# Slot rounds of a two-layer decoder: squares between the Tanhs, the state summed on GpSimd, three rounds written out

**Profile.** How to read it: one execution, slowest core, us unless ns; L and a number is a source line. 1 busy time by engine, 2 the same in 40 slices (tenths; PEclk the granted TensorE clock), 3 DMA queues, 4 the chain that set the end, 5 groups by cost and what they waited for, 6 DMA issues and landing times.

```text
span 1012.9 us, 17800 instructions
## 1 busy us (share of the span) xinstructions
PE 846.1 (84%) x7042; PEld 435.4 (43%) x7045; DVE 688.3 (68%) x1544; ACT 551.3 (54%) x798; POOL 370.9 (37%) x399
## 2 busy tenths in 40 slices
PE   2699999998878887999987799989899869797645
PEld 1255555555544445556655234333333323343324
DVE  4777777775555548788897777677777724545687
ACT  3255655555555544544553465647566557567444
POOL 2334334441333543200010556555656540220344
PEclk9799999999999989999999799999999988898857
DMA  8000000001000000000000000000000000000001
GB/s 281 21 1 2 1 1 2 2 1 48 1 1 2 1 1 2 1 1 2 1 1 1 1 2 1 1 1 2 1 1 2 2 1 1 0 0 0 1 1 42
DMA packets 3903, 10.94 MB, mean 11 GB/s; under 512 B 1110, under 2 KB 1622, under 8 KB 3491
## 3 DMA queue, kind: packets, MB, share of 16 engines
q1 hardware_dynamic: 3824, 9.83, 3.0%
HBM read 8.78 MB, written 1.05 MB: 10 GB/s over the span
## 4 chain that ended last, share of the span: by engine, by line
PE 62%; DVE 19%; ACT 8%; POOL 5%; issue 4%; DMA 1%; SPq 0%; POOLq 0%; ACTq 0%; DVEq 0%
PE sum_bank L1556 13%; PE ring_bank L1474 10%; PE pair_bank L1339 9%; PE pair_bank L1507 6%; DVE Mneg L1043 6%; PE ring_bank L1339 5%; PE sum_bank L1339 4%; PE sel_bank L1339 4%; ACT probs L688 2%; POOL ex L488 2%; DVE stats L910 2%; PE ring_bank L1565 2%; POOL probs L555 1%; PE pair_bank L1683 1%; PE pair_bank L1686 1%
## 5 line engine op out<-in xcount | busy, mean ns | idle before, releaser
L1043 DVE TENSOR_REDUCE Mneg<-ring_bank 128x1 f16<-128x512 f32 (+3 forms) x576 | 312.5, 576 | 105.3 <-PE ring_bank L1474 60.0
L688 ACT ACTIVATE probs<-pair_bank 128x1024 f32<-128x1024 f32 (+2 forms) x256 | 240.5, 970 | 128.5 <-PE pair_bank L1507 52.9
L503 POOL TENSOR_TENSOR probs<-Kf,c 128x2048 f16<-128x2048 f16 (+1 forms) x32 | 68.8, 2151 | 190.4 <-DVE Kf L1034 119.1
L547 POOL TENSOR_TENSOR diag<-probs,seen 128x256 f32<-128x256 f32 x128 | 92.7, 728 | 95.3 <-ACT probs L688 94.2
L1474 PE MATMUL ring_bank<-stage,Qr 128*128 128x512 f16 x256 | 96.0, 396 | 29.2 <-DVE Mneg L1043 21.7
L1474 PE MATMUL ring_bank<-probs,Qr 128*128 128x77 f16 (+4 forms) x512 | 98.8, 255 | 21.9 <-DVE Mneg L1043 13.2
L1556 PE MATMUL sum_bank<-probs,Vone 128*9 128x128 f32 (+4 forms) x1024 | 91.2, 439 | 8.4 <-ACT probs L688 6.7
L480 POOL TENSOR_TENSOR rstd<-rstd,half 128x4 f32<-128x4 f32 x24 | 24.3, 1012 | 167.3 <-DVE rstd L922 167.0
L1507 PE MATMUL pair_bank<-Qf,stage 128*128 128x512 f16 x256 | 76.5, 383 | 0.5 <-ACT probs L688 0.5
L743 ACT ACTIVATE probs<-pair_bank 128x512 f32<-128x512 f32 x72 | 42.7, 594 | 62.5 <-PE pair_bank L1339 62.4
L1507 PE MATMUL pair_bank<-Qf,probs 128*128 128x512 f16 (+4 forms) x320 | 74.7, 321 | 0.5 <-ACT probs L688 0.5
(11 more groups left out here) (272 smaller groups left out, 1696.4 us busy)
## 6 DMA issues: line engine op xcount, KB each, us to landing
stage<-w_split_dram SPq DMA_DIRECT2D x1, 2304.0 KB, 15.2
w<-w_down_dram SPq DMA_DIRECT2D x1, 1152.0 KB, 5.2
x<-x_in_dram SPq DMA_DIRECT2D x4, 256.0 KB, 3.5
out_dram<-x SPq DMA_DIRECT2D x4, 256.0 KB, 2.1
c<-k_dram SPq DMA_DIRECT2D x1, 641.0 KB, 6.7
diag<-pen_in_dram SPq DMA_DIRECT2D x1, 616.0 KB
w<-penT_in_dram SPq DMA_DIRECT2D x1, 616.0 KB
we<-w_slots_dram SPq DMA_DIRECT2D x1, 576.0 KB, 16.1
```

The lines of the kernel that those rows point to most:

```text
L503: nc.gpsimd.tensor_tensor(alone_of(n)[:, :, 0:kw], Kf[:, n % 2, 0:kw].unsqueeze(1).to_broadcast([P, GH, kw]), c16[:, K_HEAD:K_HEAD + GH].u ...
L547: nc.gpsimd.tensor_tensor(diag[:, u], probs[:, u].rearrange("p (r c) -> p r c", r=2)[:, :, k * P:(k + 1) * P], seen[:].unsqueeze(1).to_bro ...
L688: nc.scalar.activation(probs[:parts, (i * units + u) % slots].rearrange("p (a b) -> p a b", a=2)[:, :, 0:width], pair[:, :, 0:width], ACT. ...
L1043: last_part = nc.vector.tensor_reduce(Mneg[:, i % 2, t:t + tiles, 32 * g + M_ROW], bank[:, c:c + tiles * w].rearrange("p (t k) -> p t k", ...
```

**Starting point.**

| what | value |
|---|---|
| time, median of 3 runs | 1015.69 us (1014.3 to 1021.5) |
| profiled execution, its own time | 1014.74 us |
| its span | 1012.9 us |
| busy PE / DVE / ACT / POOL, us | 846.1 / 688.3 / 551.3 / 370.9 |
| first round, 838.1 to 877.8: busy PE / DVE / ACT / POOL, us | 34.33 / 20.20 / 25.59 / 7.33 |
| second round, 877.8 to 917.3: the same | 34.15 / 20.16 / 25.70 / 7.30 |
| third round, 917.3 to 956.8: the same | 34.09 / 21.55 / 25.12 / 7.30 |
| granted TensorE clock in the three rounds | 0.93 / 0.89 / 0.93 |

**Reference program.**

```python
for _ in range(NUM_ITERS):          # 3
    sn = rmsnorm(slots, slot_norm_w)
    q = jnp.einsum('bkd,ed->bke', sn, Wq)
    scores = jnp.einsum('bkd,bmd->bkm', q, k_proj) * scale
    attn = jax.nn.softmax(scores, axis=-2)
    attn = attn / (jnp.sum(attn, axis=-1, keepdims=True) + EPS)
    updates = jnp.einsum('bkm,bmd->bkd', attn, v_proj)
    slots = gru_cell(updates, slots, gru_wi, gru_wh, gru_bi, gru_bh)
# gru_cell: r, z = sigmoid(...), n = tanh(inn + r * hn)
#           return (1.0 - z) * n + z * h
```

**Modification.** The four batches' new state is now summed by GpSimd, behind all its other work of the round, and VectorE's order at a round's end is rewritten. Squares of the next round's state stand between the Tanhs of this round, that of batch b - 1 behind the Tanh of batch b; the fourth one comes behind the next round's table load and first power. Before the first round the squares of batches 0 to 2 and their sums are taken ahead of it, the first two ahead of the last transposed sums of the late attention, and the table load stands ahead of the last batch's normalisation. All loops over rounds are written out.

```diff
@@ GpSimd
-            with pool.Fori(0, ROUNDS) as it:
+            for it in range(ROUNDS):
+                n0 = it * B + 1
                 for b in range(B):
...
+                for b in range(B):
+                    pool.wait_ge(sm["e_zh"], n0 + b)
+                    pool.wait_ge(sm["e_k"], n0 + b)
+                    nc.gpsimd.tensor_tensor(hT[:, b], reset[:, b], work[:, b], ALU.add).then_inc(sm["e_h"], 1)
@@ ScalarE
+            def square(n, b):
+                act.wait_ge(sm["e_h"], n)
+                nc.scalar.activation(work[:, b], hT[:, b], ACT.Square).then_inc(sm["e_sq"], 1)
...
-                act.wait_ge(sm["pv_done"], PV_CREDIT + sums_before(3 * GROUPS))
-                with act.Fori(0, ROUNDS) as it:
-                    nc.scalar.preload_act_table_set("natural_log_exp_and_others")
-                    n0 = it * B + 1
-                    for b in range(B):
-                        act.wait_ge(sm["e_h"], n0 + b)
-                        nc.scalar.activation(work[:, b], hT[:, b], ACT.Square).then_inc(sm["e_sq"], 1)
-                    powers(n0, P, "e_ms", "e_ln", "e_rs", -0.5, 1.0 / D)
+                for it in range(ROUNDS):
+                    n0 = it * B + 1
+                    if it:
+                        nc.scalar.preload_act_table_set("natural_log_exp_and_others")
+                    for b in range(B):
+                        power(n0 + b, b, P, "e_ms", "e_ln", "e_rs", -0.5, 1.0 / D)
+                        if b == 0:
+                            square(n0 + 3, 3)
...
                         nc.scalar.activation(reset[:, b], reset[:, b], ACT.Tanh, bias=vec[:, V_BI + 2:V_BI + 3])\
                             .then_inc(sm["e_tn"], 1)
+                        if b and it + 1 < ROUNDS:
+                            square(n0 + B + b - 1, b - 1)
...
             for n in range(LATE, 3 * GROUPS):
                 step(n)
+            act.wait_ge(sm["pv_done"], PV_CREDIT + sums_before(3 * GROUPS) - 1)
+            square(1, 0)
+            square(2, 1)
             take_sums(3 * GROUPS - 1)
+            nc.scalar.preload_act_table_set("natural_log_exp_and_others")
             normal("slots", B - 1)
+            square(3, 2)
             slots()
@@ VectorE
-                    for k in range(B + 1):
...
-                            nc.vector.tensor_tensor(hT[:, b], reset[:, b], work[:, b], ALU.add).then_inc(sm["e_h"], 1)
+                    def candidate(b):
+                        dve.wait_ge(sm["e_n"], n0 + b)
+                        nc.vector.scalar_tensor_tensor(out=reset[:, b], in0=side_bank(b), scalar=vec[:, V_BH + 2:V_BH + 3],
+                                                       in1=reset[:, b], op0=ALU.add, op1=ALU.mult).then_inc(sm["e_a"], 1)
+                        dve.wait_ge(sm["e_a"], n0 + b)
+                        nc.vector.tensor_tensor(reset[:, b], slot_bank(b), reset[:, b], ALU.add).then_inc(sm["e_c"], 1)
+                    def kept(b):
+                        dve.wait_ge(sm["e_tn"], n0 + b)
+                        dve.wait_ge(sm["e_1z"], n0 + b)
+                        nc.vector.tensor_tensor(reset[:, b], reset[:, b], update[:, b], ALU.mult).then_inc(sm["e_k"], 1)
+                    for b in range(B):
+                        candidate(b)
+                        if b:
+                            kept(b - 1)
+                    kept(B - 1)
@@ TensorE
+                def mean_square(n, b):
+                    pe.wait_ge(sm["e_sq"], n)
+                    products(slot_bank(b), [(ones[:], work[:, b])], sm["e_ms"])
                 pe.wait_ge(sm["qfin_done"], 3 * GROUPS)
+                mean_square(1, 0)
+                mean_square(2, 1)
+                turn_sums(3 * GROUPS - 1)
                 bring(("tokens", "slots", 2))
                 bring(("tokens", "slots", 3))
+                mean_square(3, 2)
...
                         products(side_bank(b)[0:C], [(kq[:, b * C:(b + 1) * C], hT[:, b])], sm["e_s"])
-                        pe.wait_ge(sm["e_sq"], n0 + b)
-                        products(slot_bank(b), [(ones[:], work[:, b])], sm["e_ms"])
+                        if it or b == 3:
+                            mean_square(n0 + b, b)
...
-            turn_sums(3 * GROUPS - 1)
             slots()
```

More of the change, by code:

```diff
@@ L612, in _ @@
             root("slots", B - 1)
-            with pool.Fori(0, ROUNDS) as it:
+            for it in range(ROUNDS):
+                n0 = it * B + 1
                 for b in range(B):
-                    pool.wait_ge(sm["e_gz"], it * B + 1 + b)
-                    nc.gpsimd.tensor_tensor(work[:, b], hT[:, b], update[:, b], ALU.mult)\
-                        .then_inc(sm["e_zh"], 1)
+                    pool.wait_ge(sm["e_gz"], n0 + b)
+                    nc.gpsimd.tensor_tensor(work[:, b], hT[:, b], update[:, b], ALU.mult).then_inc(sm["e_zh"], 1)
                     nc.gpsimd.tensor_scalar(update[:, b], update[:, b], -1.0, 1.0, ALU.mult, ALU.add)\
                         .then_inc(sm["e_1z"], 1)
+                for b in range(B):
+                    pool.wait_ge(sm["e_zh"], n0 + b)
+                    pool.wait_ge(sm["e_k"], n0 + b)
+                    nc.gpsimd.tensor_tensor(hT[:, b], reset[:, b], work[:, b], ALU.add).then_inc(sm["e_h"], 1)
             quantised()
@@ L761, in moe, with power @@
                 high(B - 1, EXPERTS - 1)
+            def square(n, b):
+                act.wait_ge(sm["e_h"], n)
+                nc.scalar.activation(work[:, b], hT[:, b], ACT.Square).then_inc(sm["e_sq"], 1)
             def slots():
-                def powers(n0, parts, ready, logged, done, exponent, scale):
-                    for b in range(B):
[L768 to L774, removed]
-                act.wait_ge(sm["pv_done"], PV_CREDIT + sums_before(3 * GROUPS))
-                with act.Fori(0, ROUNDS) as it:
-                    nc.scalar.preload_act_table_set("natural_log_exp_and_others")
-                    n0 = it * B + 1
-                    for b in range(B):
-                        act.wait_ge(sm["e_h"], n0 + b)
-                        nc.scalar.activation(work[:, b], hT[:, b], ACT.Square).then_inc(sm["e_sq"], 1)
-                    powers(n0, P, "e_ms", "e_ln", "e_rs", -0.5, 1.0 / D)
+                def power(n, b, parts, ready, logged, done, exponent, scale):
+                    act.wait_ge(sm[ready], n)
+                    nc.scalar.activation(work[0:parts, b], slot_bank(b)[0:parts], ACT.Ln, scale=scale,
+                                         bias=eps_vec[0:parts]).then_inc(sm[logged], 1)
+                    act.wait_ge(sm[logged], n)
+                    nc.scalar.activation(work[0:parts, b], work[0:parts, b], ACT.Exp, scale=exponent)\
+                        .then_inc(sm[done], 1)
+                for it in range(ROUNDS):
+                    n0 = it * B + 1
+                    if it:
+                        nc.scalar.preload_act_table_set("natural_log_exp_and_others")
+                    for b in range(B):
+                        power(n0 + b, b, P, "e_ms", "e_ln", "e_rs", -0.5, 1.0 / D)
+                        if b == 0:
+                            square(n0 + 3, 3)
                     for b in range(B):
@@ L788, in slots @@
                                              accum_out=esum[:, b:b + 1]).then_inc(sm["e_exp"], 1)
-                    powers(n0, C, "e_ur", "e_dl", "e_rt", -1.0, 1.0)
+                    for b in range(B):
+                        power(n0 + b, b, C, "e_ur", "e_dl", "e_rt", -1.0, 1.0)
                     for b in range(B):
@@ L1180, in slots @@
                     .then_inc(sm["slot_b"], 1)
-                with dve.Fori(0, ROUNDS) as it:
+                for it in range(ROUNDS):
                     n0 = it * B + 1
@@ L1664, in slots @@
                 mm = nc.tensor.matmul
-                with pe.Fori(0, ROUNDS) as it:
+                for it in range(ROUNDS):
                     n0 = it * B + 1
```

**Predicted.** TensorE was taken to set the pace in the slot rounds, with ScalarE limiting the hand-overs after the change. Hand-overs 10.9, exit 2.1 and entry 0.5 sum to 13.5 us, so 1015.7 becomes about 1002 us, range 996 to 1009.

**After the run.** The edit saved 1.3% of the run time.

The changed kernel took 1003.87 us (median of 7 runs, 1001.05 to 1011.26) against 1015.87 us before (median of 7 runs, 1014.30 to 1021.50). The ratio is 0.9874, with a 95% interval of 0.9841 to 0.9908: faster by 1.3%. The profiled execution took 1001.23 us, its span is 999.1 us against 1012.9 us.

What follows compares the result with a forecast made beforehand.

Steps and rivals of the forecast that it cites:

- That TensorE's wait at the hand-over, and the slow products behind it, hold the round up: Slot rounds: TensorE sets the pace; of about 39.5 us, products need some 31, the rest is hand-over with 5.36 us standing.
- The walk through the new order: Hand-over: states at 871.7, 873.6, 875.7, 877.0, last square about 879.6, eight products done near 880.5 instead of 886.85, clock holding.
- The gain of 5.4 us at each of two hand-overs, 10.9 us: Hand-overs: ScalarE's logarithms and exponentials then limit, so row-sum products start near 884.9 instead of 890.33.
- The exit, 2.1 us: After the last round: VectorE starts the final additions two to three operations earlier than 955.29, gaining 2.1 us.
- The entry, 0.5 us net: Before round one: early sums of squares cost over 1 us ahead of the transposes, three fewer opening products; net gain 0.5.
- The way to no gain, a table change at every Square between Tanhs: Hand-overs: six table loads of 1.28 us each and a falling clock leave about 1019 us; within 1% given 0.16.

**Why the prediction was right, and where its terms were off.**

The main cause is that TensorE no longer stands at the two hand-overs between rounds, and no longer runs slow products behind that stand, as three of the four squares of the new state now come between the Tanhs instead of behind the fourth one and a table load. A round is counted here from ScalarE's table load ahead of its Sigmoids to the next round's: 39.52 and 38.53 us before, 34.56 and 34.57 us after. With the squares alone put back, the two rounds took 6.8 us more and the kernel 1010.68 us instead of 1003.87 us; with the sums put back on VectorE, in its old order, the rounds kept 34.56 us each, and the kernel before with its loops written out and nothing else kept 39.43 and 38.50 us.

- **That TensorE's wait at the hand-over, and the slow products behind it, hold the round up.** Right. Before, TensorE stood 5.36 us and then ran its products at half the clock: granted 0.50 from 877.87 to 883.60 us. Filling the gap in the written-out kernel with six useless products, with everything else as late as before, gave 2.78 + 1.85 = 4.63 us of the 8.80 us that the two rounds of the changed kernel gain on the written-out one (77.93 - 69.13). So about half of the gain is the clock. The other 4.2 us is put down to the wait itself; it is what is left, and no run took the wait away alone. The page "TensorE: Matmul & The Clock Gate" of the Trainium skill (section "What's actually happening") says that a gate sets the array's clock by how busy the array has been. The granted clock over the hand-over agrees: 0.80 with the gap, 1.00 with the gap filled or gone.
- **The walk through the new order.** Right, to a few tenths. Placed on the time axis of the kernel before by the mark of the first round (3.82 us later), the new states of batches 0 to 2 came at 871.76, 873.75 and 875.74 us where 871.7, 873.6 and 875.7 had been said; the fourth came at 877.70 instead of 877.0, without effect, as its square waits behind the table load anyway. The eight products (scores and sums of squares) were through at 880.60, said 880.5. The expected gaps of near 1 us between them were smaller, 0.80 us at most, and the granted clock held at 1.00.
- **The gain of 5.4 us at each of two hand-overs, 10.9 us.** Over-sized: it was 4.96 and 3.96 us, 8.92 us together. Two things were missed. The row-sum products started at 885.37 on the old axis, not 884.9: not ScalarE alone limits there. In the trace after, ScalarE had read out the first batch's sum at 880.19, but VectorE took its reciprocal only at 881.06, behind the fourth batch's maximum (880.46, 0.68 us), which stands ahead of it in its stream. And one hand-over was taken for both, while the second cost 1.0 us less before (38.53 against 39.52 us). TensorE stood 5.36 us at both, but at the second the slow products ended after 4.1 us (917.39 to 921.50) instead of 5.7 us (877.87 to 883.60). Why the clock came back sooner there is open.
- **The exit, 2.1 us.** Half: 1.06 us, all of it from GpSimd's sums and VectorE's order that goes with them, as the exit took its old time again with both put back. VectorE's last multiply took 1.76 us instead of 0.68, as it ran against a GpSimd sum that had started 0.04 us earlier; with no sum on GpSimd there it took 0.69 us.
- **The entry, 0.5 us net.** Under-sized: 2.03 us, counted from the copy of the late attention's last sums to the first round's table load ahead of the Sigmoids. The two early sums of squares did hold the transposes up, by 1.04 us (copy to first transpose: 0.65 us before, 1.69 after), though the transposes then ran in 0.60 us instead of 1.02; the first score product came 1.17 us later behind the copy. But from there to the first gate products TensorE took 5.95 us instead of 9.16, so the three products that left were worth 3.21 us, more than the 2.6 us of three at their full-clock spacing of 0.86 us. The size is not firm: the same entry took 26.72 us with the squares put back and 25.59 us with the sums put back, against 26.71 us in the changed kernel. In the 25.59 us case the score products at the lower clock sped up sooner (a group of two pairs took 2.43 us instead of 3.54). No run took the entry alone.
- **The way to no gain, a table change at every Square between Tanhs.** It did not happen. The trace shows as many loads as before: 1.28 us once ahead of the logarithms and once ahead of the Sigmoids of a round, none at a Square.

With 8.92, 1.06 and 2.03 us the change is worth 12.0 us, against 13.5 us said; the errors at the hand-overs and the exit (2.0 and 1.0 us too much) were partly paid back by the entry (1.5 us too little), which is luck.

**What to carry to other kernels.**

Where TensorE is the bound and the rows show a gap followed by products at half clock, price the gap with the slow products behind it: here, of the 8.8 us that two hand-overs gave back, 4.6 us were the slow clock, which came back by filling the gap alone. Look for work of the next stage that needs only the first batch and place it in the in-order streams between the batches of this stage; a table load then stands behind three of the four squares instead of ahead of all. Moving an operation off an engine with slack paid only at the end of the loop, where that engine's next stage waited behind it (1.06 us, and nothing in the rounds).

**What the runs showed of the hardware that was not expected.**

VectorE's multiply with both operands in SBUF, which takes 0.68 us alone, looks as if it stood still while GpSimd's sum ran, where the sum had begun first. At the exit the sum ran from 939.76 to 941.02 and the multiply from 939.80 to 941.56, so it ended 0.54 us behind the sum; at a hand-over the pair reads:

```profile
870.62 1.30 POOL L624 TENSOR_TENSOR V<-probs 128x512 f32<-128x512 f32 x1 [0.70 <-DVE probs L1232]
...
871.23 1.24 DVE L1232 TENSOR_TENSOR probs<-probs 128x512 f32<-128x512 f32 x1 [0.75 <-ACT probs L806]
```

Here it ended 0.55 us behind the sum. VectorE's additions that read one operand from PSUM kept 0.69 us under the same sums, as at 869.19, where a sum ran from 868.64 to 869.93. The page "SBUF — State Buffer" of the Trainium skill (section "SBUF: two separate sides") names a port pair that VectorE, with two SBUF inputs, or GpSimd, when it reads SBUF, holds for a whole instruction, whichever starts first. These rows agree.

The part of the program ahead of the slot rounds, which the kernels share but for two squares at its end, differs from execution to execution by more than some terms of the sum. The copy of the late attention's last sums stood at 826.47, 827.99, 828.26, 828.27, 832.59 and 836.32 us in the six traces, so marks inside the slot rounds told the theories apart where whole spans would not have.
